# Two bank and order changes in an attention and feed-forward kernel: head 1's K projection takes another PSUM bank, and one output projection is issued earlier

## The chip, the cores and the metric

One Trainium2 chip, all 8 cores. Each core takes half of the rows of one of four batches (64-row blocks, alternating between the two cores of a pair) and all 16 heads. No core talks to another. The metric is the device time of the slowest core, in microseconds (us).

## The reference, cut to what matters

```python
xn = layernorm(x)                                   # x: (4, 1024, 256)
q, k, v = ((xn @ W).reshape(b, s, 16, 128).transpose(0, 2, 1, 3) for W in (Wq, Wk, Wv))
probs = softmax(where(causal, einsum('bhqd,bhkd->bhqk', q, k) * 128 ** -0.5, -inf))
attn = einsum('bhqk,bhkd->bhqd', probs, v).transpose(0, 2, 1, 3).reshape(b, s, 2048) @ Wo
h = square(relu(xn @ up_w)) @ down_w                # 256 -> 1024 -> 256
y = h + (xn @ expert_weight) * top_2(xn @ gate_w).sum()
out = x + attn + (y - mean(y)) * rsqrt(var(y) + eps) * gamma + beta
```

## The kernel before

**How the work is tiled.** Every operand of a product is held as two parts, high and low, and a product is three matmuls (high by low, low by high, high by high), made by the helper at L560. ScalarE (ACT) makes a high part by copying (L742), and VectorE (DVE) or GpSimd (POOL, the helper at L490) makes the low part by subtracting the high part from the source. So nearly every result goes through the same hand-overs: TensorE writes a PSUM bank, ACT copies the high part, DVE or POOL makes the low part, and TensorE reads both.

**The order of the work** is written out by hand as a list of steps, `(kind, n, i, bank)`: PROLOGUE (L67), then PERIOD (L92) once for each head with some steps shifted to a head before or after, then EPILOGUE (L104). Each of the four engines walks through the whole list in order and emits only its own part of each step, so a step's place in the list sets its place in the queue of every engine that has a part in it. In EPILOGUE `n` counts from the end: -1 is head 15, -3 head 13, -4 head 12 (for the kind "v" -1 is the last pair of heads, 7).

The kinds that matter here:

- `qk n i`: projection of head n. i = 0 and 1 are the two halves of K, i = 2 is Q. Six matmuls with 512 columns on TensorE, then the high part on ACT, then the low part on DVE (L932, and L930 for Q).
- `v n i`: V of pair n in four tiles. Tile 3 is only copied by ACT, into `v_tail`.
- `up`, `hid`: the hidden layer of the feed-forward part. `up n i` is 12 matmuls with 256 columns into one bank, ACT's relu (L810), and DVE's square (L949), which takes one of two buffers and so waits until POOL has made the low part of `hid` two steps earlier.
- `scores n i`: scores of query tile i of head n, masked by DVE (L978), which also finds the row maximum; `exp n i` is ACT's exponential (L829).
- `flip`: DVE transposes the exponentials (L991), and SyncE (SP) sends 16 DMAs (L459) that bring the blocks to their partitions. `part n i`: the high part of key tile i's transposed probabilities by ACT, the low part by POOL (L490) for heads up to 13 and by DVE for heads 14 and 15. The parts lie in a ring of three, so ACT waits for the `pv` three tiles before it.
- `pv n i`: probabilities by V, three matmuls that add into bank 6 (tile 6 is made at L718). `out n` makes the two parts of the sum (ACT, then DVE L1006).
- `wo n i`: output projection of head n for query tiles 2i and 2i + 1: six matmuls with 256 columns, then two instructions on DVE that add into `acc` (L1021). It waits for `out n` and for the low part of the pair's output weights (`weights n 3`, by POOL). Nothing of it is on ACT or POOL except in head 15.

**Banks.** PSUM has 8 banks (0 to 7). A step that begins to write a bank waits until the last user's result has been read; the waiting is done by TensorE in the order of its queue, so everything behind waits too:

```python
def take(*banks):                                   # L552
    for b in banks:
        if b in free:
            pe.wait_ge(*free[b])
...
free[where] = (s_qklo, qk_count(n, i))              # L604, after a qk: read by DVE
free[where] = (s_vlo, 3 * n + i + 1) if i < 3 else (s_vtail, n + 1)     # L618, after a v
free[where] = (s_sq, 4 * n + i + 1)                 # L653, after an up: squared by DVE
free[where] = (s_acc, 2 * n + i + 1)                # after a wo: added by DVE
```

`scores` with i = 0 takes bank 0, i = 1 bank 2, i = 2 banks 0 and 1, i = 3 banks 2 and 3. Around the first edited place TensorE's steps are `up 1 2` (bank 1), `up 1 3` (bank 6), `qk 1 0`, `qk 1 1` (bank 5), `qk 1 2`, `qk 2 0` (bank 3), `qk 2 1` (bank 7), `qk 2 2` (bank 5), `scores 1 0`. The last user of bank 4 before that is `v 0 3`; the one of bank 1 is `up 1 2`. Around the second place they are `v 7 0` (bank 1), `scores 15 0`, `v 7 1` (bank 3), `scores 15 1`, `pv 13 0`, `scores 15 2`, `wo 12 0` (bank 5, last used by `qk 15 1`), `pv 13 1`, `scores 15 3`, `pv 13 2`.

Of the kernel before, what the change touches and what calls it, by code (L numbers as in the profile page):

```python
# [76 lines left out]
    ("scores", 0, 1, None), ("flip", 0, 0, None), ("flip", 0, 1, None), ("weights", 1, 0, None), ("exp", 0, 1, None), ("v", 0, 2, 3),  # L77
    ("up", 1, 1, 6), ("exp", 0, 2, None), ("split", 1, 0, "pool"), ("scores", 0, 2, None), ("v", 0, 3, 4), ("down", 0, 0, 7),
    ("exp", 0, 3, None), ("scores", 0, 3, None), ("hid", 1, 0, None), ("flip", 0, 2, None), ("flip", 0, 3, None), ("weights", 1, 2, None),
    ("down", 0, 1, 5), ("up", 1, 2, 1), ("up", 1, 3, 6), ("hid", 1, 1, None), ("hid", 1, 2, None), ("hid", 1, 3, None), ("qk", 1, 0, 1),  # L80
    ("weights", 1, 1, None), ("qk", 1, 1, 5), ("qk", 1, 2, 4), ("qk", 2, 0, 3), ("qk", 2, 1, 7), ("qk", 2, 2, 5), ("scores", 1, 0, None),
    ("beta", 0, 0, None), ("scores", 1, 1, None), ("flip", 1, 0, None), ("exp", 1, 0, None), ("exp", 1, 1, None), ("down", 1, 2, 3),
    ("part", 0, 0, None), ("scores", 1, 2, None), ("part", 0, 1, None), ("exp", 1, 2, None), ("exp", 1, 3, None), ("exp", 2, 0, None),
    ("scores", 1, 3, None), ("flip", 1, 1, None), ("flip", 1, 2, None), ("flip", 1, 3, None), ("down", 1, 3, 5), ("scores", 2, 0, None),
# [17 lines left out]


EPILOGUE = [  # L104
    ("part", -3, 0, None), ("scores", -1, 0, None), ("v", -1, 1, 3), ("scores", -1, 1, None), ("pv", -3, 0, None),
    ("exp", -1, 0, None), ("part", -3, 1, None), ("part", -3, 2, None), ("scores", -1, 2, None), ("part", -3, 3, None),
    ("wo", -4, 0, 5), ("pv", -3, 1, None), ("scores", -1, 3, None), ("pv", -3, 2, None), ("exp", -1, 1, None),
    ("exp", -1, 2, None), ("pv", -3, 3, None), ("part", -3, 4, None), ("part", -3, 5, None),
    ("v", -1, 2, 4), ("exp", -1, 3, None), ("pv", -3, 4, None), ("wo", -4, 1, 0), ("pv", -3, 5, None), ("pv", -3, 6, None),
    ("out", -3, 0, None), ("part", -2, 0, None), ("part", -2, 1, None), ("v", -1, 3, 4), ("part", -2, 2, None),  # L110
# [973 lines left out]
```

How the kernel before makes its waits and increments, by code:

```python
        def wait_moved(engine, n):  # L348
            engine.wait_ge(s_moved[n % 2], 16 * GROUPS * GROUPS * (n // 2 + 1))
# [11 lines left out]
        def wait_own(engine):  # L362
            by_act = sum(step[0] == "own" and step[3] == "act" for step in STEPS)
            for made, count in ((s_xq, by_act), (s_xq_pool, 2 * KT - by_act)):
                if count:
                    engine.wait_ge(made, count)
# [44 lines left out]
        def deviations_with_act(dve, link, c):  # L411
            ts = CHAINS[c]
            h, t, u, made = (bank(SMALL_BANK, (4 * c + n) * NT, ts.stop - ts.start) for n in range(4))
            g = guess[:, ts]
            dve.wait_ge(s_root, 2 * c + 2)
            link(dve.tensor_tensor(t, h, g, ALU.mult))
            link(dve.tensor_tensor(u, t, g, ALU.mult))
            dve.scalar_tensor_tensor(out=made, in0=u, scalar=1.5, in1=g, op0=ALU.add, op1=ALU.mult)
            dve.scalar_tensor_tensor(out=rstd[:, ts], in0=u, scalar=1.5, in1=g, op0=ALU.add, op1=ALU.mult).then_inc(s_rstd, 1)
            dve.wait_ge(s_rstd, c + 1)
            dve.scalar_tensor_tensor(out=offset[:, ts], in0=made, scalar=-1.0, in1=moments[:, ts, 0], op0=ALU.mult, op1=ALU.mult).then_inc(s_offset, 1)
# [3 lines left out]
        @block.sync  # L426
# [11 lines left out]
            sp.dma_start(mask[:, S - 2 * P:S], causal).then_inc(s_mask, 16)
            sp.wait_ge(s_xt, QT + 2)
            sp.dma_start(down_raw, down_w).then_inc(s_downraw, 16)
# [4 lines left out]
            for n in range(HEADS - 1):  # L446
                sp.wait_ge(s_flip, 4 * n + 4)
                if n == 0:
```

## Time and profile before

| | us |
|---|---|
| three executions | 295.47, 295.21, 294.96 (median 295.21) |
| span of the profiled execution, slowest core (core 5) | 293.6 |
| spans of the eight cores | 291.8 to 293.6 |
| TensorE (PE) busy, core 5 | 287.2 (98% of the span) |
| DVE, ACT, POOL busy, core 5 | 217.3, 188.3, 168.2 |

The span runs from the first to the last instruction of the program on a core. A device time of its own is not listed for the profiled execution; its span lies 1.6 us under the median of the three times. "PE" rows are matmuls, "PEld" rows the loads of their weights, which run ahead of the matmul that they serve. Matmuls are pipelined: a row's start is when it begins, and its length holds the time that its results take to come out, so the next one begins long before the row ends. What TensorE really takes for a matmul is the distance between the starts of two rows. Columns of a timeline are start and length in us, engine, line of the kernel, operation, result and operands, shapes, and how many instructions were merged; in brackets the idle time before, and what ended it.

### The profile page before, as it was taken

The numbers are of one execution on the slowest core, as the hardware profiler recorded it, in microseconds if no ns is written. First come the engines' busy times: TensorE is split into PE (matmuls) and PEld (weight loads), VectorE is DVE, ScalarE is ACT, GpSimd is POOL, SyncE is SP. The second block draws the span as 40 slices with busy tenths as digits, with TensorE's granted clock in tenths as the row PEclk, the third lists the DMA queues.
The fourth block names the chain that finished last, engine by engine and source line by source line (L and its number), as shares of the span: only waits on it lengthen the run. The fifth ranks groups of instructions, "written<-read, shape, count | busy, mean of one in ns | idle before, by whom it ended". The sixth has DMA issues, their size and how long they took to land.

```text
span 293.6 us, 5485 instructions; the slowest of 8 cores (291.8 to 293.6 us)
## 1 busy us (share of the span) xinstructions
PE 287.2 (98%) x1817; PEld 261.2 (89%) x1817; DVE 217.3 (74%) x487; ACT 188.3 (64%) x393; POOL 168.2 (57%) x184
## 2 busy tenths in 40 slices
PE   7999999999999999999999999999999999999994
PEld 7889998898989898989898998989898989898994
DVE  3993653777889587868887787778776878585883
ACT  2597645646857585676667675858585847476752
POOL 1368827736576958196827684677548553646011
PEclk9998999999999999999999999999999999999999
DMA  6838022605463546253634554364525351525102
GB/s 171 241 99 226 2 73 76 167 9 131 131 150 93 145 96 187 54 122 119 161 93 117 135 137 115 81 172 114 133 75 148 86 131 42 129 44 151 34 2 71
DMA packets 24572, 32.75 MB, mean 112 GB/s; under 512 B 4576, under 2 KB 21088, under 8 KB 24416
## 3 DMA queue, kind: packets, MB, share of 16 engines
q1 hardware_dynamic: 22304, 25.06, 31.7%
q0 software_dynamic: 2240, 7.34, 11.0%
q8 instruction: 15, 0.25, 0.4%
q14 instruction: 13, 0.11, 0.2%
HBM read 12.20 MB, written 0.52 MB: 43 GB/s over the span
## 4 chain that ended last, share of the span: by engine, by line
PE 93%; DMA 2%; DVE 2%; POOL 1%; issue 1%; ACT 1%; DVEq 0%; SPq 0%; ACTq 0%
PE ps L560 89%; PE ps L718 2%; DMA acc_y<-x_own 2%; PE ps L586 1%; PE ps L684 1%; POOL up_or_pT L490 0%; POOL v_or_hidden L490 0%; ACT up_or_pT L742 0%; DVE acc_y L1021 0%; DVE stats L876 0%; DVE acc_y L910 0%; DVE blocks_or_relu L949 0%; ACT v_or_hidden L742 0%; PE ps L578 0%; PE ps L574 0%
## 5 line engine op out<-in xcount | busy, mean ns | idle before, releaser
L490 POOL TENSOR_TENSOR w_lo<-w_raw_or_others,w_hi 128x512 fp32r<-128x512 f32 x32 | 41.6, 1301 | 45.1 <-ACT w_hi L742 45.1
L490 POOL TENSOR_TENSOR up_or_pT<-xq_eg_or_moved,up_or_pT 128x512 fp32r<-128x512 f32 (+2 forms) x42 | 41.8, 1021 | 33.6 <-ACT up_or_pT L742 33.4
L829 ACT ACTIVATE prob_or_up_raw<-ps,neg_max 128x256 f32<-128x256 f32 (+1 forms) x64 | 50.7, 792 | 15.6 <-DVE neg_max L978 15.5
L978 DVE CUSTOM_DVE_ANT_0 ps<-ps,mask 128x256 f32<-128x256 f32 (+1 forms) x64 | 52.3, 837 | 6.6 <-PE ps L560 5.7
L490 POOL TENSOR_TENSOR up_or_pT<-down_or_moved,up_or_pT 128x512 fp32r<-128x512 f32 (+2 forms) x42 | 42.2, 1016 | 18.7 <-ACT up_or_pT L742 18.6
L742 ACT ACTIVATE qk_hi<-ps 128x512 fp32r<-128x512 f32 x48 | 28.3, 597 | 25.7 <-PE ps L560 24.4
L932 DVE TENSOR_TENSOR qk_lo<-ps,qk_hi 128x512 fp32r<-128x512 f32 x32 | 22.1, 691 | 26.5 <-ACT qk_hi L742 26.5
L560 PE MATMUL ps<-w_lo,xT_hi 128*128 128x256 f32 x128 | 37.6, 294 | 0.0
L560 PE MATMUL ps<-w_hi,xT_lo 128*128 128x256 f32 x128 | 36.5, 285 | 0.0
L560 PE MATMUL ps<-xT_lo,w_hi 128*128 128x512 f32 x92 | 36.3, 395 | 0.1
L560 PE MATMUL ps<-xT_hi,w_hi 128*128 128x512 f32 x92 | 36.4, 396 | 0.0
L560 PE MATMUL ps<-w_hi,xT_hi 128*128 128x256 f32 x128 | 36.2, 283 | 0.0
L560 PE MATMUL ps<-xT_hi,w_lo 128*128 128x512 f32 x92 | 36.2, 394 | 0.0
L560 PE MATMUL ps<-qk_hi,qk_lo 128*128 128x512 f32 (+1 forms) x96 | 34.4, 358 | 0.0
L560 PE MATMUL ps<-qk_hi 128*128 128x512 f32 (+1 forms) x96 | 34.3, 357 | 0.0
L560 PE MATMUL ps<-qk_lo,qk_hi 128*128 128x512 f32 (+1 forms) x96 | 34.2, 356 | 0.0
L991 DVE STREAM_TRANSPOSE blocks_or_down_raw<-prob_or_up_raw 128x512 f32<-128x512 f32 (+1 forms) x48 | 27.6, 604 | 6.8 <-ACT prob_or_up_raw L829 5.4
L742 ACT ACTIVATE up_or_pT<-xq_eg_or_moved 128x512 fp32r<-128x512 f32 (+2 forms) x48 | 23.5, 522 | 12.4 <-PE ps L560 11.4
L560 PE MATMUL ps<-up_or_pT,v_or_hidden 128*128 128x256 f32 (+7 forms) x156 | 29.8, 317 | 0.1
L560 PE MATMUL ps<-up_or_pT,v 128*128 128x512 f32 (+5 forms) x144 | 29.7, 326 | 0.2 <-POOL up_or_pT L490 0.2
L1021 DVE SCALAR_TENSOR_TENSOR acc_y<-ps,prob_rcp,acc_y 128x256 f32<-128x256 f32 x63 | 27.0, 469 | 0.9 <-PE ps L560 0.8
L742 ACT ACTIVATE up_or_pT<-down_or_moved 128x512 fp32r<-128x512 f32 (+2 forms) x42 | 20.5, 522 | 10.5 <-PE ps L560 9.9
(125 smaller groups left out, 647.0 us busy)
## 6 DMA issues: line engine op xcount, KB each, us to landing
xq_eg_or_moved<-blocks_or_down_raw SPq DMA_DIRECT2D x128, 80.0 KB, 2.4
down_or_moved<-blocks_or_relu SPq DMA_DIRECT2D x112, 80.0 KB, 2.1
w_raw_or_others<-w POOLq DMA_DIRECT2D x28, 256.0 KB, 3.6
w_raw_or_others<-w SPq DMA_DIRECT2D x4, 256.0 KB, 8.6
prob_or_up_raw<-up_w SPq DMA_DIRECT2D x2, 512.0 KB, 8.4
blocks_or_down_raw<-down_w SPq DMA_DIRECT2D x1, 1024.0 KB, 7.6
acc_y<-x_own SPq DMA_DIRECT2D x2, 256.0 KB, 3.8
w_raw_or_others<-x SPq DMA_DIRECT2D x2, 256.0 KB, 7.3
```

The source lines that it names most:

```text
L490: return pool.tensor_tensor(dst, raw, high.bitcast(F32), ALU.subtract)
L560: mm = pe.matmul(dst, w_parts[a], m_parts[c], start=first and i == 0, stop=final and i == 2)
L586: mm = pe.transpose(bank(where, (k * len(tiles) + a) * P, P), xn_tile(t)[:, k * P:(k + 1) * P], ident[:, :])
L684: mm = pe.transpose(bank(where, t * P, P), prob_at(t)[:, i * P:(i + 1) * P], ident[:, :])
L718: mm = pe.matmul(bank(pieces[-1][0], OWN - queries, queries), v[:, h], seen, start=False, stop=a == 1)
L742: return act.activation(dst, src, ACT.Copy, scale=scale)
L829: act.activation(prob_at(i), sc_cols(i), ACT.Exp, bias=neg_max[:, at:at + 1], scale=-1.0, accum_out=prob_sum[:, at:at + 1]).then_inc(s_exp, 1)
L932: ins = dve.tensor_tensor(qk_out(n, i, qk_lo), qk_in(n, i, where), h, ALU.subtract)
L978: dve.tensor_tensor_reduce(out=sc_cols(i), in0=sc_cols(i), in1=mask[:, S - 2 * P * (i + 1):S], scale=1.0, scalar=MASKED, op0=ALU.add, op1= ...
L991: ins = dve.transpose(blocks_of(n, gs, i), keys)
L1021: ins = dve.scalar_tensor_tensor(out=acc[:, t, :], in0=bank(where, a * D, D), scalar=prob_rcp[:, at:at + 1], in1=acc[:, t, :], op0=ALU.mul ...
```

## The change

Head 1's first half of K goes to bank 4 and its Q to bank 1, so the two swap banks. In EPILOGUE `wo 12 0` moves from behind `scores 15 2` to ahead of `pv 13 0`. Bank 5 stays its bank. Nothing is added or left out.

```diff
@@ PROLOGUE
-    ("down", 0, 1, 5), ..., ("hid", 1, 3, None), ("qk", 1, 0, 1),
-    ("weights", 1, 1, None), ("qk", 1, 1, 5), ("qk", 1, 2, 4), ("qk", 2, 0, 3), ("qk", 2, 1, 7), ("qk", 2, 2, 5), ("scores", 1, 0, None),
+    ("down", 0, 1, 5), ..., ("hid", 1, 3, None), ("qk", 1, 0, 4),
+    ("weights", 1, 1, None), ("qk", 1, 1, 5), ("qk", 1, 2, 1), ("qk", 2, 0, 3), ("qk", 2, 1, 7), ("qk", 2, 2, 5), ("scores", 1, 0, None),
@@ EPILOGUE
-    ("part", -3, 0, None), ("scores", -1, 0, None), ("v", -1, 1, 3), ("scores", -1, 1, None), ("pv", -3, 0, None),
+    ("part", -3, 0, None), ("scores", -1, 0, None), ("v", -1, 1, 3), ("scores", -1, 1, None), ("wo", -4, 0, 5), ("pv", -3, 0, None),
     ("exp", -1, 0, None), ("part", -3, 1, None), ("part", -3, 2, None), ("scores", -1, 2, None), ("part", -3, 3, None),
-    ("wo", -4, 0, 5), ("pv", -3, 1, None), ("scores", -1, 3, None), ("pv", -3, 2, None), ("exp", -1, 1, None),
+    ("pv", -3, 1, None), ("scores", -1, 3, None), ("pv", -3, 2, None), ("exp", -1, 1, None),
```

## Rows read from the trace of the kernel before

**Rows 1.** The page: share of the span and granted clock in 40 slices

```profile
PE 287.2 (98%) x1817; PEld 261.2 (89%) x1817; DVE 217.3 (74%) x487; ACT 188.3 (64%) x393; POOL 168.2 (57%) x184
...
PEclk9998999999999999999999999999999999999999
```

**Rows 2.** The chain that ended last, in order of time: start us, length us, what

```profile
44.97 1.29 POOL v_or_hidden L490
...
46.36 0.70 DVE blocks_or_relu L949
...
91.35 14.97 PE ps L560 x90
...
262.62 0.63 ACT up_or_pT L742
...
263.33 1.29 POOL up_or_pT L490
```

**Rows 3.** Waits of PEld, TensorE's weight loads: total us, times, longest us

```profile
PEld ps L560 <- issue: 1.1, 3, 0.6
```

**Rows 4.** Timeline of PE at head 1's K: start us, length us

```profile
43.99 3.01 PE L560 MATMUL ps<-xq_eg_or_moved,up_or_pT 128*128 128x256 f32 x24
47.11 0.51 PE L560 MATMUL ps<-xT_lo,w_hi 128*128 128x512 f32 x1
47.45 0.39 PE L560 MATMUL ps<-xT_hi,w_lo 128*128 128x512 f32 x1
```

**Rows 5.** Timeline of ACT: V's last tile is copied out of its bank

```profile
39.42 0.59 ACT L742 ACTIVATE v_tail_or_eg_raw<-ps 128x512 f32<-128x512 f32 x1
```

**Rows 6.** Timeline of DVE after head 1's K

```profile
52.80 0.69 DVE L932 TENSOR_TENSOR qk_lo<-ps,qk_hi 128x512 fp32r<-128x512 f32 x1 [0.46 <-ACT qk_hi L742]
```

**Rows 7.** Timeline of PE at head 13's first probability steps (x2: two matmuls merged)

```profile
264.19 0.40 PE L560 MATMUL ps<-qk_hi 128*128 128x512 f32 x1
264.76 0.69 PE L560 MATMUL ps<-up_or_pT,v 128*128 128x512 f32 x2 [0.17 <-POOL up_or_pT L490]
...
265.06 0.62 PE L560 MATMUL ps<-up_or_pT,v 128*128 128x512 f32 x2
...
265.52 0.40 PE L560 MATMUL ps<-qk_lo,qk_hi 128*128 128x512 f32 x1
...
266.57 0.28 PE L560 MATMUL ps<-w_lo,up_or_pT 128*128 128x256 f32 x1
...
267.28 0.77 PE L560 MATMUL ps<-up_or_pT,v 128*128 128x448 f32 x3
267.88 0.40 PE L560 MATMUL ps<-qk_lo,qk_hi 128*128 128x512 f32 x1
```

**Rows 8.** Timeline of DVE at the same place

```profile
262.12 0.68 DVE L1006 TENSOR_TENSOR up_or_pT<-ps,up_or_pT 128x512 fp32r<-128x512 f32 x1
...
266.76 0.97 DVE L978 CUSTOM_DVE_ANT_0 ps<-ps,mask 128x768 f32<-128x768 f32 x1 [0.86 <-PE ps L560]
```

**Rows 9.** Timeline of POOL at the same place

```profile
260.69 1.29 POOL L490 TENSOR_TENSOR w_lo<-w_raw_or_others,w_hi 128x512 fp32r<-128x512 f32 x1 [2.46 <-ACT w_hi L742]
...
265.57 1.29 POOL L490 TENSOR_TENSOR up_or_pT<-down_or_moved,up_or_pT 128x512 fp32r<-128x512 f32 x1 [0.96 <-ACT up_or_pT L742]
```

**Rows 10.** Timeline of PEld: a weight load and the matmul that it serves

```profile
267.16 0.31 PEld L560 LDWEIGHTS ps<-up_or_pT,v 128*128 128x128 f32 x2
```

**Rows 11.** Timeline of ACT at the same place

```profile
265.38 0.94 ACT L742 ACTIVATE up_or_pT<-down_or_moved 128x384 fp32r<-128x384 f32 x2
266.21 0.68 ACT L829 ACTIVATE prob_or_up_raw<-ps,neg_max 128x512 f32<-128x512 f32 x1
266.78 0.20 ACT L829 ACTIVATION_READ_ACCUMULATOR prob_or_up_raw<-ps,neg_max 128x1 f32 x1
```

**Rows 12.** Timeline of POOL in head 1: a subtraction of the same size

```profile
82.47 1.29 POOL L490 TENSOR_TENSOR w_lo<-w_raw_or_others,w_hi 128x512 fp32r<-128x512 f32 x1
```

**Rows 13.** Timeline of DVE in head 1: two accumulations of an output projection

```profile
83.19 0.87 DVE L1021 SCALAR_TENSOR_TENSOR acc_y<-ps,prob_rcp,acc_y 128x256 f32<-128x256 f32 x2
```

More of the change, by code:

```diff
@@ L79 @@
     ("exp", 0, 3, None), ("scores", 0, 3, None), ("hid", 1, 0, None), ("flip", 0, 2, None), ("flip", 0, 3, None), ("weights", 1, 2, None),
-    ("down", 0, 1, 5), ("up", 1, 2, 1), ("up", 1, 3, 6), ("hid", 1, 1, None), ("hid", 1, 2, None), ("hid", 1, 3, None), ("qk", 1, 0, 1),
-    ("weights", 1, 1, None), ("qk", 1, 1, 5), ("qk", 1, 2, 4), ("qk", 2, 0, 3), ("qk", 2, 1, 7), ("qk", 2, 2, 5), ("scores", 1, 0, None),
+    ("down", 0, 1, 5), ("up", 1, 2, 1), ("up", 1, 3, 6), ("hid", 1, 1, None), ("hid", 1, 2, None), ("hid", 1, 3, None), ("qk", 1, 0, 4),
+    ("weights", 1, 1, None), ("qk", 1, 1, 5), ("qk", 1, 2, 1), ("qk", 2, 0, 3), ("qk", 2, 1, 7), ("qk", 2, 2, 5), ("scores", 1, 0, None),
     ("beta", 0, 0, None), ("scores", 1, 1, None), ("flip", 1, 0, None), ("exp", 1, 0, None), ("exp", 1, 1, None), ("down", 1, 2, 3),
```

## The prediction

> **What bounds the kernel now.** I read the page's shares first: TensorE is busy for 98% of the span, and its clock is granted to nine tenths or more in every slice but one, early on [rows 1]. So the time is TensorE's own work plus the few moments in which its queue stands. The chain of waits in order of time shows where these are. A period of a head is one unbroken piece of 14.97 us on TensorE [rows 2], and the chain has twelve such pieces, so nothing is to be gained or lost there by other engines. Twice the chain leaves TensorE. At 44 to 47 us it goes over ACT's high part of `hid`, POOL's low part and DVE's square of `up 1 2` (46.36 + 0.70 = 47.06), and back to TensorE at 47.11 [rows 2, 4]. At 262 to 265 us it goes over ACT's and POOL's parts of head 13's key tile 0 (POOL ends at 263.33 + 1.29 = 264.62), back to TensorE at 264.76 [rows 2, 7]. The busy share hides both: the length of a matmul's row covers the gap behind it, and for the second gap TensorE's row shows 0.17 us idle where the weight loads' longest wait is 0.6 us [rows 3, 7]. So I measure by starts.
>
> **Part A, the bank of head 1's K.** In the kernel before `qk 1 0` takes bank 1 and must wait for DVE's square of `up 1 2`. The 24 matmuls of `up 1 2` and `up 1 3` end at 43.99 + 3.01 = 47.00; a row of 256 columns is 0.28 long and such rows follow each other by (267.28 - 266.57) / 6 = 0.12 us [rows 4, 7]. So the last began at 46.72, the first of `qk 1 0` was due at 46.84 and the second, by the 0.23 us of 512 columns ((265.52 - 265.06) / 2 = 0.23), at 47.07. It began at 47.45 [rows 4]. The stall cost 0.38 us. In bank 4 the step waits for `v_tail`, which ACT had copied at 39.42 + 0.59 = 40.01 [rows 5]: 6.8 us early. Bank 1 is now wanted by `qk 1 2`, twelve matmuls or 2.8 us later, near 49.6; the square is done at 47.06. What is late next? `qk 2 2` takes bank 5, which DVE must have read out for `qk 1 1` at 52.80 + 0.69 = 53.49 [rows 6]. DVE's and ACT's pace there is set by the hidden layer and does not move. `qk 2 2` begins 30 matmuls behind the first of `qk 1 0`: 46.84 + 30 x 0.232 = 53.80, its weights 0.12 earlier (a load at 267.16 serves the matmul at 267.28), at 53.68 [rows 7, 10]. That leaves 0.2 us. Everything later follows TensorE itself. Gain of A: 0.38 us, between 0 and 0.38; the lower end needs that read-out 0.57 us later than its row.
>
> **Part B, `wo 12 0` ahead of `pv 13 0`.** Six matmuls of TensorE and DVE's two additions move; nothing of the step lies on ACT, POOL or SP, and it issues no DMA. On TensorE it passes `pv 13 0` and `scores 15 2`, on DVE the masking of `scores 15 2`. Its own waits are met: the sum's low part at 262.12 + 0.68 = 262.80, the output weights at 260.69 + 1.29 = 261.98 [rows 8, 9]; bank 5 was last used by `qk 15 1`, long read out.
> - Before: after the last matmul of `scores 15 1` (264.19) the next was due at 264.42, its second at 264.65. The second of `pv 13 0` began at 265.06 [rows 7]. The stall cost 0.41 us.
> - After: `wo 12 0` runs from 264.42 for 0.71 us (267.28 - 266.57), `pv 13 0` is due at 265.13, 0.5 us after POOL's 264.62. It takes 3 x 0.23 = 0.69, to 265.82; `scores 15 2` takes 266.57 - 265.52 = 1.05, to 266.87 [rows 7]. The 0.71 us of `wo` have moved in front, so `pv 13 1` is due 0.41 earlier than its 267.28.
> - A new wait: POOL's low part for `pv 13 1` is done at 265.57 + 1.29 = 266.86 [rows 9], and its chain (ACT's high part behind `exp 15 0`) does not move. The weight load is due 0.12 ahead of the matmul, at 266.75 [rows 10], so it stands. How late after a release? DVE's end to TensorE was 47.11 - 47.06 = 0.05, POOL's was 264.76 - 264.62 = 0.14, and the second matmul after a stall came 0.07 to 0.11 later than in a stream (265.06 - 264.76 = 0.30 and 0.34, against 0.23). So `pv 13 1` is late by 266.86 + 0.05 - 266.87 + 0.07 = 0.11 to 266.86 + 0.14 - 266.87 + 0.11 = 0.24. I take 0.15: the wait is a single one, as at 47.11, where the first wait of `pv 13 0` is one of several.
> - Behind it: `pv 13 0` ends 0.37 later than before, and ACT's high part of tile 3 reuses its place in the ring. That moves `exp 15 1` from an end of 266.78 + 0.20 = 266.98 to 267.25 or so [rows 11], ahead of `scores 15 3`, which takes bank 2 and is due at 267.88 - 0.26 = 267.62, its weights at 267.50. Slack 0.25. DVE was idle for 0.86 us ahead of 266.76 [rows 8]; the two additions take 0.87 us (83.19) [rows 13] and end near 266.77, before `scores 15 2` wants its mask at 267.06. They are covered.
>
> Gain of B: 0.41 - 0.15 = 0.26, from 0 (both slacks missed) to 0.41.
>
> **A rule against B.** DVE's additions now run at 265.90 to 266.77, on top of POOL's subtraction of 265.57 to 266.86 that `pv 13 1` waits for; before, DVE stood idle there. In head 1 the same two kinds lie on each other, POOL 82.47 to 83.76 and DVE 83.19 to 84.06, and POOL took 1.29 us, as it did beside an idle DVE [rows 9, 12, 13]. The Trainium skill, "SBUF — State Buffer", section "SBUF: two separate sides", has the two engines share one port pair as an exclusive lock, held for a whole instruction, when a VectorE operation has two SBUF inputs and the GpSimd operation reads SBUF. The additions read one tensor from PSUM and one, with a column, from SBUF. If that counted, POOL would stand for their 0.87 us; by that rule the sum would be 295.44, by the rows it is 294.57.
>
> **The sum.** 0.38 + 0.26 = 0.64 us off the span: 293.6 becomes 292.96. The profiled execution has only its span; 1.6 us lie between it and the median, and the change touches nothing outside the span. So 295.21 - 0.64 = 294.57 us. No DMA is moved; the 16 of each head are issued by a flip and a `pv` that come earlier with TensorE.
>
> **The rivals.**
> - *No new wait at `pv 13 1`*: 295.21 - 0.38 - 0.41 = 294.42. For it: POOL's end and the due time differ by 0.01 us. Against: the weight load is due before. 12%.
> - *Only A pays*: POOL's and ACT's chains, which pace `pv 13 1` and `scores 15 3`, take B's gain back. 294.83. Slack 0.25 speaks against, two tight places for. 14%.
> - *Only B pays, or A by half*: DVE's read-out of bank 5 holds `qk 2 2`. 294.76 to 294.95. 9%.
> - *Nothing pays*: the gaps are filled by a later one of the same size, for instance a DMA that does not move. 295.2. The unbroken pieces speak against it. 6%.
> - *Slower*: DVE's two additions hold POOL's subtraction for 0.87 us. `pv 13 1` is then late by 0.15 + 0.87 = 1.02, and the sum is 0.38 + 0.41 - 1.02 = -0.23: 295.44. It decides from 0.64 us of hold on. The overlap at 82.47 is against it. 4%.
>
> **How the numbers follow.** The forecast has 55%. A measurement of this kernel tells some 0.2%, 0.59 us, from no change; the forecast's 0.64 lies just beyond, so about six tenths of it and nearly all of the first rival count as faster: 0.33 + 0.11, with a little from the others 0.46. Same: the rest of the forecast and the cases of half a gain, 0.49. Slower: 0.05. The range takes in the cases from 294.42 to 294.95 and the 0.25 us by which the three times spread: 294.2 to 295.15.
>
> **What would show it.** A: no gap ahead of head 1's K; weight loads of `up` and `qk` in step. B: `wo 12 0` and `pv 13 0` in one stream, and a small new wait of PEld for POOL ahead of `pv 13 1`, with its second matmul 0.64 us earlier than 267.48 (267.28 and 0.20) counted from the same start. POOL's subtraction longer than 1.32 us would show the lock; a wait ahead of `qk 2 2` or `scores 15 3` would show the slacks missed. If both gaps are gone and the span is not shorter by about 0.6 us, the reading of starts is wrong.

## The result, and the profile after

The changed kernel takes 294.38 us (median of 22 executions, 294.07 to 295.06) against 295.10 us for the kernel before on the same chips; the ratio is 0.9976 with a 95% interval of 0.9965 to 0.9987. That is 0.71 us faster by the ratio, between 0.38 and 1.03 us by its interval, so it is clear of no change at all, though small. The forecast was 0.64 us. In some of the later executions, of the kernel before as of the edited ones, one die showed a lower granted clock (down to 0.82) and the time was some 30 us longer; the ratios and the mean spans below leave these out.

Single executions spread by more than the effect, and the traces show where: the spans of the eight cores before lie between 291.8 and 293.6 us, yet from the start of `up 1 2` to that of the last output projection they need 245.08 to 245.27 us. Most of the spread arises ahead of that, as `up 1 2` starts between 42.27 and 43.99 us, and some behind the last output projection (4.17 to 4.60 us). So below I compare stretches between starts of TensorE's steps on every core, which repeat to a few hundredths, beside the times.

The page's busy shares and clock, beside [rows 1] (the page is that of the slowest core, here core 7, before core 5):

```profile
PE 287.0 (98%) x1817; PEld 261.3 (89%) x1817; DVE 217.2 (74%) x487; ACT 188.2 (64%) x393; POOL 168.2 (57%) x184
...
PEclk9999999999999999999999999999999999999998
```

The shares say nothing of the change. TensorE on core 5 at head 1's K, beside [rows 4] of the same core:

```profile
43.61 3.02 PE L560 MATMUL ps<-xq_eg_or_moved,up_or_pT 128*128 128x256 f32 x24
46.46 0.39 PE L560 MATMUL ps<-xT_lo,w_hi 128*128 128x512 f32 x1
46.69 0.39 PE L560 MATMUL ps<-xT_hi,w_lo 128*128 128x512 f32 x1
```

From the first matmul of `up 1 2` to the second of head 1's K it was 47.45 - 43.99 = 3.46 us; now it is 46.69 - 43.61 = 3.08. The gap of 0.38 us is gone, and the two rows stand 0.23 apart as in a stream. TensorE and POOL at the second place, core 5, beside [rows 7, 9]:

```profile
263.44 0.39 PE L560 MATMUL ps<-qk_hi 128*128 128x512 f32 x1
263.67 0.28 PE L560 MATMUL ps<-w_lo,up_or_pT 128*128 128x256 f32 x1
...
264.38 0.86 PE L560 MATMUL ps<-up_or_pT,v 128*128 128x512 f32 x3
265.08 0.40 PE L560 MATMUL ps<-qk_lo,qk_hi 128*128 128x512 f32 x1
...
266.00 0.28 PE L560 MATMUL ps<-qk_hi 128*128 128x256 f32 x1
266.17 0.87 PE L560 MATMUL ps<-up_or_pT,v 128*128 128x448 f32 x3
266.88 0.40 PE L560 MATMUL ps<-qk_lo,qk_hi 128*128 128x512 f32 x1
```

```profile
264.82 1.29 POOL L490 TENSOR_TENSOR up_or_pT<-down_or_moved,up_or_pT 128x512 fp32r<-128x512 f32 x1 [0.96 <-ACT up_or_pT L742]
```

`wo 12 0` follows `scores 15 1` by 0.23 us, `pv 13 0` follows it without a gap, and `pv 13 1` begins at 266.17, 0.06 behind the end of POOL's subtraction (266.11) and 0.05 later than the 0.12 us behind 266.00 at which it was due. Its three matmuls take 0.71 us to the next step instead of 267.88 - 267.28 = 0.60: the restart costs another 0.1. So the new wait cost 0.15 us: 0.05 of lateness and 0.1 of restart. DVE and ACT there, core 5:

```profile
265.01 0.87 DVE L1021 SCALAR_TENSOR_TENSOR acc_y<-ps,prob_rcp,acc_y 128x256 f32<-128x256 f32 x2
266.32 0.96 DVE L978 CUSTOM_DVE_ANT_0 ps<-ps,mask 128x768 f32<-128x768 f32 x1 [0.43 <-PE ps L560]
```

```profile
265.71 0.67 ACT L829 ACTIVATE prob_or_up_raw<-ps,neg_max 128x512 f32<-128x512 f32 x1
266.28 0.19 ACT L829 ACTIVATION_READ_ACCUMULATOR prob_or_up_raw<-ps,neg_max 128x1 f32 x1
```

The two additions lie wholly on top of POOL's subtraction, which still took 1.29 us, and DVE was idle again before its next mask. `exp 15 1` ended at 266.47, 0.4 us before `scores 15 3` at 266.88.

A wait that the prediction did not have stands in the chain of waits of the slowest core (core 7), in order of time. SPq is SP's queue issuing a DMA; a DMA row ends when its data has landed, that is, when it has arrived and the waiting engine is told:

```profile
18.61 56.15 PE ps L560 x372
...
267.69 2.23 SPq L459
...
271.84 2.10 DMA xq_eg_or_moved<-blocks_or_down_raw
273.96 0.64 ACT up_or_pT L742
274.62 0.70 DVE up_or_pT L1000
275.33 0.14 issue
275.46 3.90 PE ps L560 x24
```

The piece of 56.15 us is the first gap's absence. But the chain now leaves TensorE at another place: the last of head 14's 16 DMAs landed at 273.94, ACT and DVE made the parts of key tile 0, and `pv 14 0` began at 275.46. On cores 5, 6 and 7 it waited 0.38, 0.18 and 0.39 us, and its second matmul came 0.07 us later still, the restart; on the other five it did not wait at all. In the kernel before only core 0 had waited, 0.06 us plus its restart. On each of these four cores one of the 16 issues had taken SP 1.85 to 2.23 us instead of some 0.6, as the row of 2.23 us above.

### The profile page after: what moved, and what is told of

Same layout as the page of the kernel before. It is cut to its first block, busy times and chain, and to the rows that moved or that the text cites. A ratio compares the mean times of both kernels' runs of the same rounds, so it can differ in the third digit from the quotient of the medians.

```text
span 293.2 us, 5485 instructions; the slowest of 8 cores (291.4 to 293.2 us)
## 1 busy us (share of the span) xinstructions
PE 287.0 (98%) x1817; PEld 261.3 (89%) x1817; DVE 217.2 (74%) x487; ACT 188.2 (64%) x393; POOL 168.2 (57%) x184
## 3 DMA queue, kind: packets, MB, share of 16 engines
q0 software_dynamic: 2240, 7.34, 12.8%
## 4 chain that ended last, share of the span: by engine, by line
PE 89%; SPq 4%; DMA 2%; DVE 2%; issue 1%; ACT 1%; DVEq 0%
PE ps L560 85%; SPq L459 4%; PE ps L718 2%; DMA acc_y<-x_own 2%; DMA xq_eg_or_moved<-blocks_or_down_raw 1%; PE ps L586 1%; PE ps L684 1%; ACT prob_or_up_raw L829 0%; ACT up_or_pT L742 0%; DVE acc_y L1021 0%; DVE stats L876 0%; DVE blocks_or_down_raw L991 0%; DVE acc_y L910 0%; DVE up_or_pT L1000 0%; PE ps L578 0%
## 5 line engine op out<-in xcount | busy, mean ns | idle before, releaser
L490 POOL TENSOR_TENSOR w_lo<-w_raw_or_others,w_hi 128x512 fp32r<-128x512 f32 x32 | 41.6, 1301 | 44.2 <-ACT w_hi L742 44.1
L490 POOL TENSOR_TENSOR up_or_pT<-xq_eg_or_moved,up_or_pT 128x512 fp32r<-128x512 f32 (+2 forms) x42 | 41.9, 1021 | 34.8 <-ACT up_or_pT L742 34.6
L490 POOL TENSOR_TENSOR up_or_pT<-down_or_moved,up_or_pT 128x512 fp32r<-128x512 f32 (+2 forms) x42 | 42.1, 1015 | 18.5 <-ACT up_or_pT L742 18.4
```

What stands on the lines that cost most here:

```text
L490: return pool.tensor_tensor(dst, raw, high.bitcast(F32), ALU.subtract)
```

## The experiments

Stretches of TensorE, from start to start, in us: the median of the eight cores, and for the fourth one and the sum also the longest of the eight.

| | up 1 2 to scores 1 0 | to scores 15 1 | to scores 15 3 | to pv 14 1 (longest) | to wo 15 3 | sum (longest) |
|---|---|---|---|---|---|---|
| before | 11.59 | 208.13 | 4.20 | 8.92 (9.05) | 12.26 | 245.11 (245.27) |
| the change | 11.22 | 208.14 | 3.91 | 8.93 (9.39) | 12.26 | 244.46 (244.94) |
| e1_bank_only | 11.22 | 208.14 | 4.19 | 8.93 (9.03) | 12.26 | 244.74 (244.86) |
| e2_order_only | 11.60 | 208.13 | 3.91 | 8.94 (9.01) | 12.26 | 244.86 (244.91) |
| e3_change_again | 11.22 | 208.14 | 3.91 | 8.93 (9.00) | 12.26 | 244.46 (244.53) |
| e4_both_early | 11.22 | 208.14 | 3.76 | 8.91 (8.97) | 12.27 | 244.30 (244.37) |
| e5_part_early | 11.22 | 208.14 | 3.76 | 8.91 (9.15) | 12.26 | 244.30 (244.52) |
| e6_exp_flip_early | 11.22 | 208.14 | 3.91 | 8.93 (8.93) | 12.26 | 244.46 (244.46) |
| e7_change_two_dmas | 11.22 | 208.14 | 3.91 | 10.07 (10.47) | 12.28 | 245.61 (246.01) |
| e8_before_two_dmas | 11.58 | 208.15 | 4.20 | 9.73 (10.00) | 12.27 | 245.94 (246.20) |
| e9_turn_in_gap | 11.22 | 208.14 | 3.76 | 8.91 (8.91) | 12.04 | 244.07 (244.08) |
| e10_both_early_again | 11.22 | 208.14 | 3.76 | 8.91 (9.08) | 12.26 | 244.29 (244.71) |

**Each half alone, and the whole again.** e1 is the first hunk of the diff, e2 the second, e3 both.

> Head 1's K and Q swap banks, nothing else. Theory (the two gains add, each is its own gap): no gap ahead of head 1's K, TensorE from there to 264 us is 0.38 us earlier, the gap of about 0.41 us at head 13's first probability step stays, and the time is 0.38 us under the kernel before (ratio 0.9987). Rival (the bank swap's gain is given back before the end, the whole gain is the moved projection): ratio 1.000. Head 14's 16 DMAs follow TensorE by the same 0.38 us, so they are no later against it than before and no new wait of 0.1 us or more stands at head 14's first probability step beyond what the kernel before can show.

> Head 12's first output projection precedes head 13's first probability step, the banks stay. Theory: the gap at head 1's K stays (0.38 us), the one at 264 us is gone, head 13's second probability step is late by 0.15 us for POOL, so TensorE gains 0.26 us there. Head 14's DMAs do not come earlier by those 0.26 us, as they hang on flips before 261 us, so on the cores on which they land last the gain is spent waiting at head 14's first probability step: the time falls by 0 to 0.26 us (ratio 0.9991 to 1.000). Rival (that wait is not the DMAs' but comes from ACT's and DVE's own queue): it would show on all eight cores alike, with the same length.

> The changed kernel once more, on the chip of the other three. Theory: ratio 0.9978 to 0.9987, the gain of the bank swap and of the order together, less a wait of 0 to 0.4 us at head 14's first probability step, of a length that differs from core to core with the landing of head 14's last DMA and equals that landing plus 1.5 us. Rival (a fixed chain on ACT and DVE): the wait has the same length on every core that shows it and no relation to the landing.

Ratios of the times to the kernel before: e1 0.9993 (0.9984 to 1.0002), e2 1.0004 (0.9995 to 1.0013), e3 0.9981 (0.9973 to 0.9990). The times tell the whole from the kernel before, but not either half, and the halves' ratios together (0.9997) fall short of the whole's 0.9981, by about as much as their intervals allow. The stretches tell both. The bank swap takes 0.37 us off the first stretch and nothing off another, on all eight cores; the moved projection takes 0.29 us off the third (4.20 to 3.91). The two add: 0.37 + 0.29 = 0.66, against 245.11 - 244.46 = 0.65. Each half leaves the other's gap alone. In the waits of the weight loads on core 5 the second gap, 0.6 us, stands in e1, and the first, 0.3 us, in e2:

```profile
PEld ps L560 <- issue: 1.1, 3, 0.6
```

```profile
PEld ps L560 <- DVE blocks_or_relu L949: 0.3, 1, 0.3
```

In e2 no core waited at `pv 14 0`, and in e3 none did either, though on four cores of e2 and one of e3 it began only 1.53 to 1.58 us behind the landing, and its second matmul was up to 0.07 us late. So the wait is not a fixed part of the change, and e3 could not decide between its theory and its rival. e2's time did not fall although its stretch did: the interval reaches down to 0.9995, the stretch would give 0.9991. The spans on record help here, as there are eight for each execution: their mean over all cores lies under that of the kernel before (292.26 us) by 0.36 us in e1, 0.14 in e2, 0.61 in e3 and 0.79 in e4, with 95% intervals of some 0.15 us to either side. That agrees with the stretches (0.37, 0.25, 0.65, 0.81), though for e2 it does not exclude zero.

**Is it the DMAs?** Two kernels put two more transfers, whose data nobody reads, ahead of head 14's on SP, e7 in the changed kernel and e8 in the kernel before. Each has a single execution. The diff leaves out the tile `spare`, its semaphore, and the wait for them at the end.

```diff
+                if n == HEADS - 2:
+                    for a in range(2):
+                        sp.dma_start(spare[:, a * 32:a * 32 + 32], x_own[:, 0, a * 32:a * 32 + 32]).then_inc(s_spare, 16)
                 for m in range(GROUPS * GROUPS):
                     sp.dma_start(*move(n, m)).then_inc(s_moved[n % 2], 16)
```

> The changed kernel with two more DMAs, of 16 KB each into a tile that nobody reads, ahead of head 14's 16 on SP. Theory (pv 14 0 starts at the later of its turn and landing plus 1.53 us): the landing comes 1.2 to 1.4 us later, pv 14 0 waits 0.4 to 1.3 us on every core, and starts 1.52 to 1.55 us after the landing on each. Rival (the DMAs have slack enough and the wait is ACT's and DVE's): nothing changes.

> The kernel before with the same two more DMAs, of 16 KB each into a tile that nobody reads, ahead of head 14's 16 on SP. Theory: TensorE reaches pv 14 0 later by the 0.28 us that the moved projection would save, so the waits are about 0.28 us shorter than with the change: 0.1 to 1.0 us over the cores, start again 1.52 to 1.55 us after the landing. Rival (the change itself delays the DMAs): the waits are 0, since the kernel before had 0 to 0.13 us of them.

The chain of waits in e7 (core 6) and in e8 (core 7); lines stand five lower in both:

```profile
272.81 2.11 DMA xq_eg_or_moved<-blocks_or_down_raw
...
274.94 0.64 ACT up_or_pT L747
...
275.61 0.70 DVE up_or_pT L1005
...
276.44 1.72 PE ps L565 x7
```

```profile
272.30 2.11 DMA xq_eg_or_moved<-blocks_or_down_raw
...
274.44 0.64 ACT up_or_pT L747
...
275.10 0.70 DVE up_or_pT L1005
...
275.94 1.14 PE ps L565 x4
```

`pv 14 0` begins at 276.44, 1.52 us behind the landing at 274.92, and at 275.94, 1.53 behind 274.41. That distance is 1.52 or 1.53 us on all sixteen cores of the two kernels, which all waited, and on the three that waited in the changed kernel. Where a core does not wait, it is 1.53 to 3.0. The step starts at the later of its turn and the landing plus 1.53 us: this is shown. Their single times, 295.25 and 295.33 us, lie above the 294.64 us of the kernel before beside them. The waits were 0.55 to 1.47 us in e7 (mean 1.00, the longest above the 1.3 expected) and 0.16 to 1.00 in e8 (mean 0.65). In both kernels SP begins head 14's DMAs 1.40 us ahead of `scores 15 1`, and they land on average 11.62 and 11.55 us behind it: the moved projection does not delay them. The kernel before thus has some 0.3 us more slack there, which is what the moved projection takes away: it brings TensorE forward behind the flips on which the DMAs hang. Where the DMAs decide, its gain is gone: from `scores 15 1` to `pv 14 1` the table gives 3.91 + 10.07 = 13.98 us in e7 and 4.20 + 9.73 = 13.93 in e8. The rivals, a chain of ACT and DVE alone and a delay of the DMAs themselves, fall.

**Taking the waits away.** e5 moves one `part` step for ACT, e6 an exponential and a flip, e4 and e10 do both.

```diff
-    ("part", -3, 0, None), ("scores", -1, 0, None), ("v", -1, 1, 3), ...
-    ("exp", -1, 0, None), ("part", -3, 1, None), ("part", -3, 2, None), ...
+    ("part", -3, 0, None), ("scores", -1, 0, None), ("part", -3, 1, None), ("v", -1, 1, 3), ...
+    ("exp", -1, 0, None), ("part", -3, 2, None), ...
```

```diff
 STEPS = all_steps()
+EARLY = [("exp", 14, 3, None), ("flip", 14, 3, None)]
+STEPS = [s for step in STEPS if step not in EARLY for s in (EARLY if step == ("qk", 15, 2, 4) else []) + [step]]
```

> The changed kernel with the high part of head 13's key tile 1 ahead of V's tile on ACT alone. Theory: the stretch of TensorE from scores 15 1 to scores 15 3 is 3.91 us in the changed kernel, 0.15 us of it the wait for POOL; it becomes 3.76 us on all cores. Head 14's DMAs stay, so its first probability step is the later of its turn and 1.53 us after their landing, and some cores may wait up to 0.5 us there. Rival (the late start was TensorE's own restart, not POOL's low part): 3.91 us stays.

> The changed kernel with head 14's last exponential and flip ahead of head 15's Q on ACT and DVE alone. Theory: SP begins head 14's 16 DMAs 0.6 us earlier against TensorE, pv 14 0 is no more than 0.05 us late on any core, and the stretch from scores 15 1 to scores 15 3 stays at 3.91 us. Rival (the wait of pv 14 0 comes from ACT and DVE behind output 13): the largest wait over the cores stays at 0.2 to 0.4 us.

> The changed kernel with two more steps moved: the high part of head 13's key tile 1 ahead of V's tile on ACT, and head 14's last exponential and flip ahead of head 15's Q on ACT and DVE. Theory: POOL has the low part of tile 1 1 us earlier, so the 0.15 us at head 13's second probability step are gone; head 14's DMAs are issued 0.6 us earlier, so the wait at head 14's first probability step is gone. Time 0.15 us to 0.5 us under the changed kernel (ratio to the kernel before 0.996 to 0.9975). Rival (these waits are not what holds the end): the same time as the changed kernel.

> The kernel of e4_both_early again, beside the one above on the same chip. Theory: ratio to the kernel before 0.9965 to 0.9978, the sum of 0.37, 0.28 and 0.15 us with no wait at pv 14 0 longer than 0.1 us on any core. Rival (the first look was luck): a ratio of the changed kernel's, 0.998 or more.

With the earlier `part` the third stretch is 3.76 us on all cores, in e5, e4 and e10: the 0.15 us were POOL's low part. With the earlier flip SP begins 4.37 us ahead of `pv 13 0` instead of 3.67, and head 14's DMAs land on average 9.6 to 9.8 us behind `scores 15 1` (e4, e6, e10) instead of 10.1 to 10.5 (the change, e3, e5). In e6 `pv 14 0` waits on no core, while in e5 cores 2 and 4 wait 0.16 and 0.06; but single executions prove little here, as e3 had no wait either without that edit. The ratios of the two edits together are 0.9972 (0.9952 to 0.9992) and again 0.9972 (0.9962 to 0.9982). One expectation stands at its very edge: in e10 core 3 waited 0.10 us at `pv 14 0`, and lost 0.17 with the restart, although SP had begun 0.7 us earlier. Two of the 16 issues had taken 1.29 and 1.87 us, so the slack that the edit gives is smaller than the scatter of the landing. The same core lost another 0.25 us at `pv 1 0`, near 80 us, and its trace shows the same cause at a second place. One issue of head 1's 16 DMAs had taken 2.84 us, and the last landed at 78.30; then came ACT's high part, POOL's low part (L490) and TensorE:

```profile
78.32 1.57 ACT L742 ACTIVATE up_or_pT<-down_or_moved 128x512 fp32r<-128x512 f32 x3 [1.83 <-DMA down_or_moved<-blocks_or_relu]
...
79.04 1.28 POOL L490 TENSOR_TENSOR up_or_pT<-down_or_moved,up_or_pT 128x512 fp32r<-128x512 f32 x1 [1.93 <-ACT up_or_pT L742]
...
80.47 0.93 PE L560 MATMUL ps<-up_or_pT,v 128*128 128x512 f32 x3
```

POOL's subtraction takes longer than DVE's, so the step follows the landing by 2.17 us there and not by 1.53. The two losses make the 244.71 in the table.

**The gap that all versions have.** At `pv 15 0` TensorE waits for output 14's low part in every version: `pv 15 0` begins 0.41 to 0.42 us behind the last transpose ahead of it on every core of every version but e9, where transposes of this size otherwise follow each other by 0.11 us. e9 is e4 and puts a step that is ready into that gap.

```diff
-    ("turn", -1, 3, 4), ("turn", -1, 4, 3), ("pv", -1, 0, None), ("part", -1, 2, 1), ("wo", -2, 0, 2), ("part", -1, 3, 4),
-    ("wo", -2, 1, 7), ("pv", -1, 1, None), ("pv", -1, 2, None), ("part", -1, 4, 3), ("turn", -1, 5, 2), ("turn", -1, 6, 1),
+    ("turn", -1, 3, 4), ("turn", -1, 4, 3), ("turn", -1, 5, 2), ("pv", -1, 0, None), ("part", -1, 2, 1), ("wo", -2, 0, 7), ("part", -1, 3, 4),
+    ("wo", -2, 1, 5), ("pv", -1, 1, None), ("pv", -1, 2, None), ("part", -1, 4, 3), ("turn", -1, 6, 1),
```

> The kernel of e4_both_early, and in addition turn 15 5 (two transposes in bank 2) goes ahead of pv 15 0, where TensorE waits some 0.43 us in every version for output 14's low part; head 14's two output projections take banks 7 and 5 instead of 2 and 7. Theory: a step that is ready put into a gap takes its whole length, 0.22 us, off; the stretch from pv 14 1 to wo 15 3 falls from 12.27 to 12.05 us on all cores, and the time is 0.22 us under that of e4_both_early. Rival (bank 5 is read later than bank 7, so the second projection waits): 12.15 us or more, and no gain.

On core 0, first of e10 with DVE's low part of output 14 (L1006), then of e9; x12 and x14 are the transposes ahead of `pv 15 0`:

```profile
278.40 1.48 PE L684 MATMUL ps<-ident,prob_or_up_raw 128*128 128x128 f32 x12
...
279.23 0.69 DVE L1006 TENSOR_TENSOR up_or_pT<-ps,up_or_pT 128x512 fp32r<-128x512 f32 x1 [0.26 <-ACT up_or_pT L742]
...
280.02 0.95 PE L560 MATMUL ps<-up_or_pT,v_or_hidden 128*128 128x256 f32 x6
```

```profile
278.12 1.70 PE L684 MATMUL ps<-ident,prob_or_up_raw 128*128 128x128 f32 x14
279.75 0.95 PE L560 MATMUL ps<-up_or_pT,v_or_hidden 128*128 128x256 f32 x6
```

DVE's row ends at 279.92, 0.10 us ahead of `pv 15 0`. From the first transpose to `pv 15 0` it is 1.62 and 1.63 us: two transposes more at no cost. The last stretch falls from 12.26 to 12.04 on all cores, 0.22 us as expected. The time is 293.84 us, ratio 0.9969 (0.9956 to 0.9981), beside e10's 0.9972 on the same chip. e9 is the fastest of all versions by its stretches; the times alone do not tell it from e10. The mean of the spans over all cores is 0.80 us under the kernel before on that chip in e10 and 1.01 in e9, to 0.2 and 0.3 us.

## Why the prediction was right, and which step of it failed

- **Part A** was right to 0.01 us: 0.38 predicted, 0.37 to 0.38 measured, in the whole and alone. `qk 2 2` did not wait: DVE had read bank 5 out 0.44 us ahead of it, where the prediction's times leave 0.31.
- **Part B, the gap and the new wait** were right: 0.26 us predicted, 0.29 by stretches. The new wait cost 0.15 us as taken; the gap was 0.44 us on most cores (4.20 - 3.76) and 0.41 on core 5, from which it was read. e5 shows that POOL's low part was the cause of the new wait. The slack ahead of `scores 15 3` and DVE's two additions held.
- **The port rival** fell: with the additions on top, POOL took the same 1.29 us. By the Trainium skill, "SBUF — State Buffer", section "Who interferes with whom", a VectorE instruction with at most one SBUF input, outside the 2-port perf modes, does not contend with GpSimd; the trace agrees for these additions, whose second tensor is in PSUM. Over the eight cores before, POOL's subtractions of 512 columns took a median of 1.29 us on top of such an addition and 1.30 with DVE idle, and the additions 0.47 us each either way, so neither engine held the other up. The rival's price was wrong besides: a lock held for a whole instruction would have stopped the additions and not the subtraction, which was under way before them (265.57 and 265.90 in the prediction, 264.82 and 265.01 in the trace).
- **The step that failed** is the last sentence of the sum: "the 16 of each head are issued by a flip and a `pv` that come earlier with TensorE". It holds for A, which lies ahead of head 14's flips. It does not hold for B, which lies behind them. SP began 2.25 us ahead of `scores 15 1` before (261.46 and 263.71, core 5) and 2.26 after (260.71 and 262.97), so the DMAs stood still while TensorE came 0.29 us nearer. On three of eight cores the changed kernel waited 0.18 to 0.39 us for them, 0.26 to 0.46 with the restart. Not all of that is the change's: with the 0.29 us of slack given back, the same landings would still have held up cores 5 and 7 by 0.1 us (an estimate from these numbers), for the long issues. But on those two cores all of B's gain was taken back. The prediction gave this wait no term. It named a DMA that does not move only in the rival *Nothing pays*, at 6% and for the whole gain. The landing of a single core would not have warned either: on core 5 `pv 14 0` came 2.45 us behind it, where 1.53 is the least; in the same execution cores 0, 7 and 6 stood at 1.53, 1.74 and 1.79.
- **The total** came out near the forecast, 0.71 against 0.64 us, though this wait was missing from the sum, and that is in part luck. The wait shows only on some cores and in some executions (none in e3), and the slowest core is picked mostly by the spread ahead of 44 us. In the two traced executions the longest of the eight stretch sums fell by only 0.33 us (245.27 to 244.94), the median by 0.65.

## What to carry to other kernels

Where one engine bounds the kernel, measure a stall by the starts of its instructions, take a step that is ready and put it there, and then ask which transfer or other engine does not move along: a step gains only until the next thing that hangs on something earlier. Look at that slack on every core, not on the slowest one alone, because it scatters more than the gain. Effects of a tenth of a per cent are seen in stretches between starts that repeat to a few hundredths of a us, and hardly in the times of the slowest core; the mean span of all cores lies between.

## What the runs showed of the hardware that was not expected

The same 16 DMA issues take SP a different time on each core and in each head. In the changed kernel on core 7 (duration in ns as least, median and most):

```profile
L459 SPq DMA_DIRECT2D xq_eg_or_moved<-blocks_or_down_raw x128: 585/586/2226, 46.7 to 271.8; - x128
```

Most take 0.59 us, 6.6% of those of all cores more than 0.7 us and one 2.6 us, and the 16 of a head 10.0 to 12.8 us over all cores. Every wait at `pv 14 0` in the versions without added DMAs goes with one issue of 1.69 us or more among the 16 of that head. Why some are long stays open; no run varied it. A wait of TensorE also cost more than its length: at `pv 13 1` the first matmul was 0.05 us late and the step behind it 0.15, and at `pv 14 0` the second matmul came 0.07 us later than in a stream, whether the first had waited 0.06 us or 0.39.
